# The first pair of the down projection ahead of the second attention's values, in a kernel of two attentions and a gated feed-forward block

## The chip, the cores and the metric

The kernel runs on one core of a Trainium2 chip. The metric is the device time of one execution in microseconds (us); the time of a kernel is the median of its runs.

## What is computed

Sixteen blocks of 128 rows with 256 features go through a cross attention and then a block of self attention and feed-forward, each added through a gate tanh(g). Cut to what matters:

```python
x = x + tanh(g_xattn) * xattn(layernorm(x), ctx, ctx, times, ...)   # 16 heads of 16, keys and values by one of 8 experts
x = x + tanh(g_ffn) * ffn(layernorm(x), ...)

def ffn(x, ...):                      # per block
    order rows by score x @ w_router; h = rmsnorm(x, g1)
    o = causal 16-head attention of h in that order
    x_attn = o @ W_out.T
    h2 = rmsnorm(x + x_attn, g2)
    return x + x_attn + (silu(h2 @ W1.T) * (h2 @ W2.T)) @ W3.T
```

The capacity of the router is 128, the number of rows of a block, so that no row is left out: the order only shapes the causal mask. The hidden width is 682, padded to 768, six chunks of 128. All of it is in float32, apart from masks and maxima, which TensorE handles in bfloat16.

## The kernel before, in words

A first part sorts the context's rows by expert and projects them to keys and values. Then comes a software pipeline over the 16 blocks, and the change lies in it. Step n works on four blocks at once: the first (cross) attention of block n, the second (self) attention of block n - 1, the feed-forward of block n - 2 and the storing of block n - 3. The flags of the class Parts (has.x, has.y, has.f, has.o, and has.next for block n + 1) say which of these a step has. A step with all of them is one of 2 to 15, where 15 lacks has.next. Step 16 is written out apart (last_y), and steps 17 and 18 have only the feed-forward and the store. Steps 3 to 14 run as a loop whose body has two steps.

Each engine has its own program of such steps, in an order written out by hand, and runs it strictly in that order. Engines wait for each other through counting semaphores. An instruction that waits holds up all that stands behind it on its engine.

In each attention the scores are built twice, once with the queries along the rows for the maxima and once turned for the exponentials. The banks sx[0..3] of PSUM hold the scores of the first attention, sy[0..3] those of the second. Apart from that, sy[1] takes the down projection in its lower half and the router scores in its upper half, sy[2] takes the output of the second attention and the turned h2, sy[3] the turned h, and sx[0] and sy[0] take the weighed values.

The lines of TensorE (PE in the trace) that matter here, in the order of a step:

- L912, project: queries and keys of the second attention of block n - 1.
- L939, turn_max: the maxima of the first attention turned.
- L1090: the router scores turned. It waits for out_ready, since the output of an earlier block must have been read from sy[1].
- L919, turn_onto: h2 turned; it waits for h2_ready.
- L933, products: the second pass of the first scores, with L946, subtract_max, behind it. Then L925, masks of the second scores, and L933 again: the second scores, called Py in the prediction. Those wait for two masks that ScalarE fills into the banks (L715).
- L974, ff_up(0); L953, weigh_values of the first attention; L1125, values of block n - 1; L919, the next keys; L974, ff_up(1); L961, mix_heads of the first attention; L939, L933 and L946 for the second attention's second pass; L974, ff_up(2).
- L891, turn: the turned h of the first attention's result.
- L953, weigh_values of the second attention, which waits for all four exponentials of ScalarE (probsy_ready, L710) and is called V. ScalarE makes them in the order of banks 3, 1, 0, 2 (Y_EXPS).
- L982, ff_down(0), called FD0; L933, first_scores of block n + 1, called P, which wait for four masks filled by ScalarE (filledx1); L982, ff_down(1), FD1; L961, mix_heads of the second attention, whose stationary operand is V's result after the division; L982, ff_down(2), FD2.

Full-array matmuls appear as 128*128 in the trace. products and subtract_max use four row tiles of the array at once (32*128), weigh_values four column tiles (128*32).

VectorE (DVE) runs, from V on: swiglu(2) with L1423 last; divide, which opens with the transpose L1347 and ends with L1362; then, in the next step, reduce_max of the new first scores (L1333, three banks), residual2 (L1396), the fourth bank, ask_rms (L1399), split_max (L1339), finish (L1430, the output of a block, out_ready), normalise_x2 (L1408, h2_ready), and rank_masks (L1388 to L1392), which makes the masks of the second scores. POOL takes the root that normalise_x2 needs (L578). In the trace the tensor tile_ctx stands for hidden, silu, h2, y_out and other late tensors that share its memory, w_pad for w1_pad, w2_pad and w3_pad, bank for any bank of PSUM.

Of the kernel before, what the change touches and what calls it, by code (L numbers as in the profile page):

```python
# [29 lines left out]
G = 4  # L30
# [66 lines left out]
def build(nc, x, ctx_in, ctx0_t, times, times_t, bucket, bucket_t, pad, pad_t, g_x, g_f, wq, wkv, wo, bo,  # L97
          w_router, wqkv_t, wout_t, g1, g2, w1t, w2t, w3t, out):
    stack = ExitStack()
    with stack:  # L100
# [6 lines left out]
        def sem(name):  # L107
            return stack.enter_context(nc.semaphore(name))
# [283 lines left out]
        probsy_ready = sem("probsy_ready")  # L392
# [11 lines left out]
        out_ready = sem("out_ready")  # L404
# [453 lines left out]
        def _(pe):  # L858
# [29 lines left out]
            def turn(dst, src):  # L888

                for k in range(KC):  # L890
                    ins = pe.transpose(dst[:, k * P:(k + 1) * P], src[:, k * P:(k + 1) * P], ident[:, :])  # L891
                return ins
# [57 lines left out]
            def weigh_values(bk, v, probs):  # L950
                for c in range(C):
                    for g in range(G):
                        ins = pe.matmul(bk[SLOT * g:SLOT * g + SLOT, c * P:(c + 1) * P],  # L953
                                        v[:, (H // KC) * (c // 2) + 2 * g + c % 2, :],
                                        probs[:, g, c, :], start=(c == 0), stop=True, skip_group_check=True)
                return ins
# [21 lines left out]
            def ff_down(i, m):  # L978
                pe.wait_ge(hidden_ready, 3 * m + i + 1)
                for j in range(2):  # L980
                    n = 2 * UP_HOME[i] + j
                    ins = pe.matmul(sy[1][:, 0:D], hidden[:, n * P:(n + 1) * P], w3_pad[:, n, :],  # L982
                                    start=(i + j == 0), stop=(i == 2 and j == 1), skip_group_check=True)
                return ins
# [91 lines left out]
            def step(n, p, full=False):  # L1076
                has = Parts(n, full)
# [75 lines left out]
                if has.x:  # L1153
                    pe.wait_ge(h_ready, n + 1)
                    if has.y:
                        pe.wait_ge(probsy_ready, G * n - 3)
                    turn(sy[3], h).then_inc(h_in_psum, 1)
                if has.y:
                    pe.wait_ge(probsy_ready, G * n)
                    pe.wait_ge(vy_ready, n)  # L1160
                    weigh_values(sy[0], vy, probsy).then_inc(pvy_ready, 1)
                if has.f:
                    if not has.y:
                        pe.wait_ge(out_ready, n - 2)
                    ff_down(0, n - 2)
                if has.next and has.y:
                    first_scores(n, has.f)
                if has.f:
# [43 lines left out]
            def last_f(n, p):  # L1212
# [8 lines left out]
                ins.then_inc(ff_ready, 1)  # L1221

            pipeline(pe, step, last_y, last_f)


# [403 lines left out]
```

## Time and profile before

| | |
|---|---|
| median of 3 runs | 459.45 us (457.94 to 459.56) |
| the profiled execution, its own time | 458.69 us |
| its span in the trace | 456.9 us |
| outside the span | 1.8 us |
| TensorE clock granted | 1.0 of full speed |
| busy: PE / DVE / ACT / POOL | 430.0 / 334.9 / 276.8 / 184.7 us |
| one step in the middle (L1090 at 275.50, then at 297.30) | 21.8 us |

The times of the engines overlap, so they don't add up to the span. PE is the matmuls, PEld the loads of the stationary operand, which mostly lie beneath the matmul before. The end of a matmul is modelled, and its record overlaps the next by a little; the distance between starts is what it takes of the queue.

### The profile page before, as it was taken

To read this page: it belongs to the slowest core of one execution; us is meant where nothing else is said; L and a number is where in the kernel's file an instruction comes from. 1 tells how busy PE (TensorE), PEld (TensorE's weight loads), DVE (VectorE), ACT (ScalarE), POOL (GpSimd) and SP (SyncE) were. 2 spreads that over 40 slices of the span, in tenths; PEclk is the share of its full clock that TensorE was granted. 3 is DMA by queue.
4 is the path that set the end of the run, shared out by engine and by line. 5 is a ranking of instruction groups with operands and counts; after the bars stand their busy time and mean duration, and the time that the engine had idled before them with its cause. 6 is when DMAs were issued, how large, how long until landed. Compare 5 with 4: busy or idle time off the path is not lost.

```text
span 456.9 us, 11780 instructions
## 1 busy us (share of the span) xinstructions
PE 430.0 (94%) x4153; PEld 324.9 (71%) x4153; DVE 334.9 (73%) x968; ACT 276.8 (61%) x587; POOL 184.7 (40%) x396
## 2 busy tenths in 40 slices
PE   2989999988899999999999999999999999999897
PEld 1445454975587878787878887878787787878576
DVE  6615578266787978787879787979797887878553
ACT  1033444556676777767677777676777677765231
POOL 6478607742533434243434343433343434320200
PEclk9999999999999999999999999999999999999999
DMA  6759973700001010101000000000010101000000
GB/s 199 252 162 361 255 240 117 241 24 13 24 13 48 3 48 1 46 9 37 23 23 23 23 23 23 23 23 26 20 34 11 34 11 46 0 14 1 12 1 24
DMA packets 18737, 28.73 MB, mean 63 GB/s; under 512 B 3310, under 2 KB 11032, under 8 KB 18712
## 3 DMA queue, kind: packets, MB, share of 16 engines
q1 hardware_dynamic: 15160, 21.18, 13.4%
q0 software_dynamic: 2256, 6.82, 5.7%
q10 hardware_dynamic: 1296, 0.41, 0.4%
q8 instruction: 15, 0.25, 0.2%
q14 instruction: 10, 0.08, 0.1%
HBM read 18.57 MB, written 7.86 MB: 58 GB/s over the span
## 4 chain that ended last, share of the span: by engine, by line
PE 80%; DVE 6%; ACT 5%; issue 4%; DMA 3%; POOL 2%; SPq 0%; POOLq 0%
PE bank L974 17%; PE bank L933 12%; PE bank L982 10%; PE bank L903 8%; PE bank L953 7%; PE bank L912 7%; PE bank L961 6%; PE bank L1125 3%; PE bank L869 3%; ACT bank L715 3%; PE bank L891 2%; DMA wkv_sb<-in_wkv 2%; PE bank L939 1%; DMA kv_raw<-kv_sorted,kv_index 1%; DVE shuty_t L1392 1%
## 5 line engine op out<-in xcount | busy, mean ns | idle before, releaser
L715 ACT ACTIVATE bank<-shut_now 128x512 f32<-128x512 bf16 x112 | 65.8, 600 | 56.2 <-DVE maxx_pad L1333 36.1
L974 PEld LDWEIGHTS bank<-tile_ctx,w_pad 128*128 128x128 f32 x704 | 82.2, 192 | 12.4 <-issue 7.2
L974 PE MATMUL bank<-tile_ctx,w_pad 128*128 128x128 f32 x704 | 89.5, 280 | 0.5 <-ACT tile_ctx L776 0.5
L1333 DVE TENSOR_REDUCE maxy_pad<-bank 128x4 f32<-128x512 f32 x64 | 39.8, 685 | 30.4 <-PE bank L933 30.4
L982 PE MATMUL bank<-w_pad,tile_ctx 128*128 128x256 f32 x192 | 51.3, 394 | 0.0
L1333 DVE TENSOR_REDUCE maxx_pad<-bank 128x4 f32<-128x512 f32 x64 | 41.0, 685 | 7.8 <-PE bank L933 6.9
L578 POOL TENSOR_TENSOR powy_out<-square,neg_half 128x2 f32<-128x2 f32 x16 | 11.5, 716 | 83.0 <-DVE square L1399 83.0
L903 PE MATMUL bank<-wkv_sb,tile_ctx_t 128*128 x88 | 41.7, 598 | 0.6 <-ACT tile_ctx_t L692 0.5
L982 PEld LDWEIGHTS bank<-w_pad,tile_ctx 128*128 128x128 f32 x192 | 34.2, 189 | 10.6 <-issue 7.1
L715 ACT ACTIVATE bank<-shuty_t 128x512 f32<-128x512 bf16 x64 | 38.0, 598 | 2.1 <-DVE maxy_pad L1333 1.7
L710 ACT ACTIVATE probsy<-bank 128x512 f32<-128x512 f32 x64 | 33.1, 602 | 6.7 <-PE bank L946 6.6
L568 POOL TENSOR_TENSOR split_held<-neg_half 1x1 f32<-1x1 f32 x64 | 14.9, 232 | 51.4 <-ACT kx_t L800 26.8
L710 ACT ACTIVATE probsx<-bank 128x512 f32<-128x512 f32 x64 | 32.8, 593 | 2.9 <-PE bank L946 2.9
L578 POOL TENSOR_TENSOR powh_out<-powh_in,neg_half 128x2 f32<-128x2 f32 x16 | 11.4, 710 | 50.8 <-DVE powh_in L1328 50.8
L912 PEld LDWEIGHTS bank<-h_t,wqkv_sb 128*128 128x128 f32 x256 | 31.0, 192 | 1.1 <-issue 0.3
L912 PE MATMUL bank<-h_t,wqkv_sb 128*128 128x128 f32 x256 | 31.3, 275 | 0.0
L1347 DVE STREAM_TRANSPOSE mixed_blocks<-bank 128x512 f32<-128x512 f32 x32 | 22.6, 705 | 8.8 <-PE bank L953 8.8
L1415 DVE SCALAR_TENSOR_TENSOR tile_ctx<-tile_ctx,bank 128x256 f32<-128x256 f32 x48 | 19.8, 413 | 8.4 <-ACT tile_ctx L723 8.4
L536 POOL DMA_INDIRECT tile_ctx<-in_ctx,tile_index x22 | 22.9, 1041 | 6.6 <-issue 6.0
L903 PEld LDWEIGHTS bank<-wkv_sb,tile_ctx_t 128*128 128x128 f32 x88 | 15.1, 190 | 12.4 <-issue 12.3
L560 POOL TENSOR_TENSOR kv_held<-neg_half 1x1 f32<-1x1 f32 x16 | 3.0, 185 | 49.6 <-issue 49.5
L933 PE MATMUL bank<-ky_split,qk_t 32*128 32x256 f32 x256 | 18.3, 400 | 4.5 <-ACT bank L715 3.5
(214 smaller groups left out, 913.9 us busy)
## 6 DMA issues: line engine op xcount, KB each, us to landing
wkv_sb<-in_wkv SPq DMA_DIRECT2D x8, 512.0 KB, 10.3
kv_sorted<-probsy SPq DMA_DIRECT2D x12, 256.0 KB, 6.4
kv_sorted<-w_pad SPq DMA_DIRECT2D x10, 256.0 KB, 3.4
out<-tile_ctx SPq DMA_DIRECT2D x16, 128.0 KB, 1.7
qx_t<-wkv_sb SPq DMA_DIRECT2D x15, 128.0 KB, 2.0
x_all<-in_x SPq DMA_DIRECT2D x3, 512.0 KB, 8.3
time_rows<-in_times SPq DMA_DIRECT2D x1, 960.0 KB, 5.5
wqkv_sb<-in_wqkv_t SPq DMA_DIRECT2D x1, 768.0 KB, 9.6
```

Of the source, the lines that this page charges most:

```text
L536: pool.indirect_dma_start(out=tile_ctx[:, i, :], out_offset=None, in_=ctx_in, in_offset=bass.IndirectOffsetOnAxis(ap=tile_index[:, i:i + 1 ...
L578: pool.tensor_tensor(dst[:, :], src, neg_half[:, :], ALU.pow).then_inc(done, 1)
L710: act.activation(probs[:, g, :, :], side[g][:, :].rearrange("p (c m) -> p c m", c=C), ACT.Exp, scale=SCALE).then_inc(done, 1)
L715: act.activation(bk[:, :].rearrange("p (c m) -> p c m", c=C), mask.unsqueeze(1).to_broadcast([P, C, P]), ACT.Copy, scale=NEG).then_inc(don ...
L903: ins = pe.matmul(banks[6 - i % 2][:, :], tile_ctx_t[i % 2][:, k, :], wkv_sb[:, k, bass.ds(expert, 1), :].rearrange("p a n -> p (a n)"), s ...
L912: ins = pe.matmul(dst[:, m * P:(m + 1) * P], w[:, k, m * P:(m + 1) * P], act_t[:, k, :], start=(k == 0 and m < clear), stop=(k == KC - 1), ...
L933: ins = pe.matmul(side[g][:, k * 2 * P:(k + 1) * 2 * P].rearrange("p (e m) -> p e m", e=2), a[rows, k, :], b[rows, k, :, :], start=False, ...
L953: ins = pe.matmul(bk[SLOT * g:SLOT * g + SLOT, c * P:(c + 1) * P], v[:, (H // KC) * (c // 2) + 2 * g + c % 2, :], probs[:, g, c, :], start ...
L961: ins = pe.matmul(dst, attn_t[:, k, :], w[:, k, :], start=(clear and k == 0), stop=(k == KC - 1), skip_group_check=True)
L974: ins = pe.matmul(bk[:, j * P:(j + 1) * P], w[:, k, c * P:(c + 1) * P], h2_t[:, k, :], start=(j + k == 0), stop=(k == KC - 1), skip_group_ ...
L982: ins = pe.matmul(sy[1][:, 0:D], hidden[:, n * P:(n + 1) * P], w3_pad[:, n, :], start=(i + j == 0), stop=(i == 2 and j == 1), skip_group_c ...
L1333: ins = dve.tensor_reduce(pad[:, :, g, 0], side[g][:, :].rearrange("p (c m) -> p c m", c=C), AX.X, ALU.max)
```

## The change

In the program of TensorE, ff_down(0) moves from behind weigh_values of the second attention to ahead of it. In the steps that have a second attention it now waits for two of its four exponentials, those of banks 3 and 1, since bank 1 is where the down projection goes. Behind it, weigh_values waits for all four, as before, and first_scores follows at once. The other engines' programs stay as they are, as do the steps 16 to 18.

```diff
                     turn(sy[3], h).then_inc(h_in_psum, 1)
+                if has.f:
+                    if has.y:
+                        pe.wait_ge(probsy_ready, G * n - 2)
+                    else:
+                        pe.wait_ge(out_ready, n - 2)
+                    ff_down(0, n - 2)
                 if has.y:
                     pe.wait_ge(probsy_ready, G * n)
                     pe.wait_ge(vy_ready, n)
                     weigh_values(sy[0], vy, probsy).then_inc(pvy_ready, 1)
-                if has.f:
-                    if not has.y:
-                        pe.wait_ge(out_ready, n - 2)
-                    ff_down(0, n - 2)
                 if has.next and has.y:
                     first_scores(n, has.f)
                 if has.f:
```

## Rows read from the trace of the kernel before

**Rows 1.** The page: busy shares, and the chain that ended last by engine.

```profile
PE 430.0 (94%) x4153; PEld 324.9 (71%) x4153; DVE 334.9 (73%) x968; ACT 276.8 (61%) x587; POOL 184.7 (40%) x396
...
PE 80%; DVE 6%; ACT 5%; issue 4%; DMA 3%; POOL 2%; SPq 0%; POOLq 0%
```

**Rows 2.** Timeline, PE, end of step 9: start us, duration us, work, [idle before].

```profile
282.74 0.38 PE L919 MATMUL bank<-ident,kv_raw 128*128 128x128 f32 x2
...
282.96 1.95 PE L974 MATMUL bank<-tile_ctx,w_pad 128*128 128x128 f32 x16
...
289.11 0.38 PE L891 MATMUL bank<-ident,h 128*128 128x128 f32 x2
...
289.45 1.08 PE L953 MATMUL bank<-probsy,vy 128*32 128x128 f32 x32
...
290.46 1.13 PE L982 MATMUL bank<-w_pad,tile_ctx 128*128 128x256 f32 x4
...
291.52 1.15 PE L933 MATMUL bank<-kx_split,qx_t 32*128 32x256 f32 x16
...
292.60 1.13 PE L982 MATMUL bank<-w_pad,tile_ctx 128*128 128x256 f32 x4
...
293.57 1.03 PE L961 MATMUL bank<-wout_sb,attny_t 128*128 128x256 f32 x4
...
294.43 1.03 PE L982 MATMUL bank<-w_pad,tile_ctx 128*128 128x256 f32 x4
...
295.29 1.95 PE L912 MATMUL bank<-h_t,wqkv_sb 128*128 128x128 f32 x16
```

**Rows 3.** Timeline, ACT, same stretch.

```profile
287.33 2.07 ACT L710 ACTIVATE probsy<-bank 128x512 f32<-128x512 f32 x4 [0.42 <-PE bank L946]
...
289.59 1.77 ACT L715 ACTIVATE bank<-shut_now 128x512 f32<-128x512 bf16 x3
```

**Rows 4.** Timeline, DVE, from step 9 into step 10.

```profile
290.30 0.42 DVE L1423 SCALAR_TENSOR_TENSOR tile_ctx<-bank,tile_ctx 128x256 f32<-128x256 f32 x1
...
290.64 0.71 DVE L1347 STREAM_TRANSPOSE mixed_blocks<-bank 128x512 f32<-128x512 f32 x1
...
292.74 1.89 DVE L1333 TENSOR_REDUCE maxx_pad<-bank 128x4 f32<-128x512 f32 x3
...
296.32 0.48 DVE L1430 SCALAR_TENSOR_TENSOR tile_ctx<-bank,gates,tile_ctx 128x256 f32<-128x256 f32 x1
296.84 0.35 DVE L1408 TENSOR_SCALAR tile_ctx<-tile_ctx,powy_out 128x256 f32<-128x256 f32 x1
...
297.61 0.35 DVE L1388 SCALAR_TENSOR_TENSOR tied<-bank,score,later 128x128 f32<-128x128 f32 x1 [0.42 <-PE bank L1090]
```

**Rows 5.** Timeline, start of step 10: PE, its weight loads and ACT.

```profile
297.30 0.28 PE L1090 MATMUL bank<-ident,score 128*128 128x128 f32 x1
297.30 0.25 PEld L919 LDWEIGHTS bank<-ident,tile_ctx 128*128 128x128 f32 x2
297.41 0.38 PE L919 MATMUL bank<-ident,tile_ctx 128*128 128x128 f32 x2
...
297.72 1.15 PE L933 MATMUL bank<-qx_split,kx_t 32*128 32x256 f32 x16
...
298.70 1.12 ACT L715 ACTIVATE bank<-shuty_l 128x512 f32<-128x512 bf16 x2
...
299.87 1.15 PE L933 MATMUL bank<-ky_split,qk_t 32*128 32x256 f32 x16 [0.25 <-ACT bank L715]
```

**Rows 6.** Waits over the span: us in total, times, longest us.

```profile
PEld bank L933 <- ACT bank L715: 11.4, 18, 0.8
...
DVE tied L1388 <- PE bank L1090: 5.9, 14, 0.4
```

**Rows 7.** Timeline, end of step 15 and start of the next.

```profile
423.22 0.73 PEld L961 LDWEIGHTS bank<-wout_sb,attny_t 128*128 128x128 f32 x4 [0.48 <-DVE attny_t L1362]
...
425.89 0.29 PE L1178 MATMUL bank<-ident,score 128*128 128x128 f32 x1 [0.67 <-DVE tile_ctx L1430]
```

## The prediction, made before the changed kernel was run

> **What bounds the kernel now.** I read the page first, then the timeline of one middle step queue by queue, then the table of waits, then the last full step. The page has TensorE busy for 94% of the span and in 80% of the chain that ended last [rows 1], so at first sight the kernel ends when TensorE runs out of work. That share is an average, though, and the change acts on one place, the end of each step. There the timeline of PE [rows 2] shows the turn of h (L891, 289.11), the values of the second attention V (L953, 289.45), the first pair of the down projection FD0 (L982, 290.46), the next first scores P (L933, 291.52), the second pair FD1 (292.60), the mix of the heads (L961, 293.57), the third pair FD2 (294.43), and step 10 opens with L912 at 295.29. No row of that stretch bears an idle time. V is released by the last of four exponentials, which end at 287.33 + 2.07 = 289.40 [rows 3], 0.05 ahead of V's start.
>
> The rows of VectorE [rows 4] are what I look at next, because V's result goes there. The division of the second attention opens with L1347 at 290.64, V having ended at 289.45 + 1.08 = 290.53. Behind it, in one queue, stand the maxima of the next first scores (L1333, 292.74), the output of an earlier block (L1430, 296.32) and the normalised h2 (L1408, ending at 296.84 + 0.35 = 297.19). None of these rows has an idle time before it; the first that has one is L1388, 0.42 behind L1090 of PE. PE needs h2 for L919, whose weight load begins at 297.30 and whose matmul begins at 297.41 [rows 5]. So h2 comes 0.11 ahead of its use: the queue of VectorE from the division of V to h2, 297.19 - 290.64 = 6.55 us long, is nearly a second critical path, though the chain of the page gives DVE only 6%. The one slack of PE nearby is ahead of the second scores Py (L933, 299.87), where PE idles 0.25 for two mask fills of ScalarE (298.70 + 1.12 = 299.82) [rows 5]. The waits table tells that it recurs in every step, as does the 0.42 of L1388 [rows 6].
>
> **The change part by part.** No instruction is added or taken away; in steps 2 to 15, 14 of them, FD0 moves ahead of V. No DMA and no instruction of SP or POOL moves.
>
> *The new wait of FD0* is for two of four exponentials instead of all. Half of 2.07 past 287.33 is 288.4 [rows 3], long before FD0's turn, and PE does not wait. FD0's own input was ready in either place. Cost nothing; should that cover go, all four end at 289.40, 0.07 after FD0 could start.
>
> *FD0 at its new place.* The turn's two transposes take 0.22 to the next plain matmul (L919 at 282.74, L974 at 282.96 [rows 2]), so FD0 starts at 289.33. A pair of the down projection takes 0.86 to its successor where both neighbours use the whole array (FD2, 294.43 to 295.29), 0.97 behind tiled work (FD1, 292.60 to 293.57) and 1.06 between two tiled groups (FD0, 290.46 to 291.52) [rows 2]. Going from tiled to whole thus costs 0.11 and from whole to tiled 0.09. At its new place FD0 has only the second: 0.95. V starts at 290.28 instead of 289.45, 0.83 later, and ends at 291.36.
>
> *V beside P.* No row shows work of 128x32 tiles followed by work of 32x128 tiles. V takes 1.01 to its successor before whole-array work (289.45 to 290.46) [rows 2]. Lower bound: no price for the switch, 0.09 less, 0.92. Upper bound: the 0.09 that entering a tiled group costs on top, 1.10. That is P at 291.20 to 291.38; I take 1.01, 291.29. The Trainium skill ("TensorEngine Tiling (Array Packing)", section Key Properties) says that going over to another tiling mode, not merely to another tile, drains the array. By that rule the pair V and P still pays for one switch, three switches are left of four, and PE's part would be the middle value rather than the lower one. It does not decide the forecast, since P has another bound: the third of its mask fills ends at 289.59 + 1.77 = 291.36 [rows 3], so P starts at about 291.39 whichever of these holds. PE gains 0.13 at P, 13 times (steps 2 to 14; step 15 has no next scores), 1.7 in all, if nothing else were late.
>
> *What is late next: the division.* It waits for V's end, 291.36, and starts some 0.03 later (L1388 starts 0.03 after L1090's end, 297.58 [rows 4, 5]), at 291.39, 0.75 later than 290.64. P ends at 291.39 + 1.15 = 292.54, before the maxima get their turn at 292.74 + 0.75 = 293.49, and the mix ends no later than before, so the queue runs on without a gap and without catching up: everything in it shifts by 0.75. POOL's root for h2 lies beneath L1430 and shifts with its input. L1430 ends at 296.80 + 0.75 = 297.55 and h2 at 297.94.
>
> *What waits for it.* PE reaches L919 0.13 earlier, but its weight load cannot begin before about 297.97 instead of 297.30: 0.67 later. Queued behind it are the second pass of the first scores (L933, 297.72), the masks and Py. PE's idle of 0.25 ahead of Py takes up that much, and Py starts 0.42 later. By the other route L1090 waits for the output of the earlier block (297.55), L1388 stands behind h2 in VectorE's queue and starts at 297.94, 0.33 later, and ScalarE's fills end 0.33 later: Py would start 0.33 later. The later route decides. The lower end for a step is 0.33, the upper 0.52 (handovers 0.1 slower than the 0.03 of the nearest row). I take 0.40, since steps alternate a little in their idle time. From Py to the next V, PE has no such slack, so the shift is not given back, and it is paid again in each step: 13 x 0.40 = 5.2.
>
> *Step 15.* Its mix already waits 0.48 for the division, and the transpose of the next step waits 0.67 for the output [rows 7]. There V's shift goes through whole, between 0.6 and 0.85: 0.75.
>
> **Sum:** 5.2 + 0.75 = 5.95. The profiled execution took 458.69, so it becomes 464.6. The median of the runs, 459.45, lies 0.76 above it; I put half of that on top: 465.0, 1.2% slower than the median. By the bounds, 13 x 0.33 + 0.6 = 4.9 to 13 x 0.52 + 0.85 = 7.6, and with both bases: 463.5 to 467.1.
>
> **The rivals.**
> 1. *TensorE alone is the bound* (faster). FD0 sheds the tiled work in front of it and the idle ahead of V: P at 291.29 instead of 291.52 gives 0.23 x 13 = 3.0, and 456 on the base of the median. For it speak 94% and 80% [rows 1]. It holds if VectorE's queue from L1347 to L1408 could start 0.75 later unnoticed; the rows leave it 0.11. Chance 0.08.
> 2. *The ledger is even.* PE gains 0.13 a step at P, and the late h2 is taken up by the idle ahead of Py and by a VectorE that runs denser than its rows tell; only step 15 and a few tenths stay: 459.5. It needs 0.4 us of slack a step that I don't find. Chance 0.08.
> 3. *Half the shift is taken up*, for instance because PE, waiting for h2, catches up on weight loads in the scores behind it: 0.2 x 13 + 0.75 = 3.4, 462.4. Chance 0.14.
> 4. *A second wait appears*: the mix, whose weights are V's quotient, stalls PE, and h2's delay comes on top, 0.6 to 0.7 a step: 13 x 0.65 + 0.85 = 9.3, 468.4. Against it: the quotients are through by 292.74, when the maxima start, 0.83 ahead of the mix at 293.57 [rows 2, 4], and they lose only 0.75 of that. Chance 0.10.
> 5. *The move is void*: V's wait for the exponentials was 0.05, so there is nothing to fill, and the order would not matter. It is part of rival 2 and gets no chance of its own.
> The forecast itself has 0.60.
>
> **How the numbers follow.** Half a percent, 2.3 us, is about what a measurement of this kernel can tell from no change. Slower by more than that: the forecast, rivals 3 and 4, 0.84. Within it: rival 2, 0.08. Faster: rival 1, 0.08. The range reaches from below rival 3 to rival 4: 461.0 to 468.2; it leaves out rivals 1 and 2 and the far end of 4.
>
> **What would show it.** Right: V starts about 1.2 behind the turn's start instead of 0.34; FD0 takes 0.95; P follows V by about 1.1; L1347 of the second attention bears an idle of 0.7 released by L953; PE bears an idle of some 0.6 ahead of L919, released by L1408 of VectorE; from one Py to the next it is about 22.2 instead of 21.8. Wrong: L1347 late but L919 with no wait (then VectorE had slack that I missed); P much later than 291.5 behind such a turn (then 128x32 and 32x128 side by side cost more than 0.1 over the rows); or a period below 21.8, by which TensorE alone is the bound.

## The result, and the profile after

The changed kernel takes 465.63 us in the median of 4 runs (464.35 to 466.83), against 459.5 for the kernel before (457.94 to 461.80, 4 runs). The two medians alone would give 1.013; the ratio on record is 1.012, 95% interval 1.009 to 1.015. The forecast was 465.0. The profiled execution took 466.83, its span 465.0. Lines of VectorE stand two higher than before (L1347 is now L1349). The page, parts 1 and 4:

```profile
PE 435.1 (94%) x4153; PEld 326.1 (70%) x4153; DVE 342.9 (74%) x968; ACT 277.7 (60%) x587; POOL 182.5 (39%) x396
...
PE 61%; DVE 16%; issue 11%; ACT 5%; POOL 3%; DMA 3%; DVEq 0%; SPq 0%; POOLq 0%; ACTq 0%
```

TensorE is busy for the same 94% as in [rows 1], in a kernel that got slower. What moved is the chain: VectorE holds 16% of it instead of 6%.

The timeline of the changed kernel, PE at the end of step 9, answers to [rows 2]:

```profile
294.27 0.38 PE L891 MATMUL bank<-ident,h 128*128 128x128 f32 x2
...
294.49 1.03 PE L982 MATMUL bank<-w_pad,tile_ctx 128*128 128x256 f32 x4
...
295.45 1.08 PE L953 MATMUL bank<-probsy,vy 128*32 128x128 f32 x32
...
296.58 1.15 PE L933 MATMUL bank<-kx_split,qx_t 32*128 32x256 f32 x16
...
297.65 1.13 PE L982 MATMUL bank<-w_pad,tile_ctx 128*128 128x256 f32 x4
...
298.62 1.04 PE L961 MATMUL bank<-wout_sb,attny_t 128*128 128x256 f32 x4
...
299.50 1.03 PE L982 MATMUL bank<-w_pad,tile_ctx 128*128 128x256 f32 x4
...
300.36 1.95 PE L912 MATMUL bank<-h_t,wqkv_sb 128*128 128x128 f32 x16
```

The order is as meant: the turn of h (294.27), FD0 (294.49), V (295.45), P (296.58). FD0 takes 0.96 to V, forecast 0.95. V starts 1.18 behind the turn's start instead of 0.34. ScalarE and VectorE of the same stretch, answering to [rows 3, 4]:

```profile
294.76 1.77 ACT L715 ACTIVATE bank<-shut_now 128x512 f32<-128x512 bf16 x3
...
295.46 0.43 DVE L1425 SCALAR_TENSOR_TENSOR tile_ctx<-bank,tile_ctx 128x256 f32<-128x256 f32 x1
...
296.60 0.72 DVE L1349 STREAM_TRANSPOSE mixed_blocks<-bank 128x512 f32<-128x512 f32 x1 [0.71 <-PE bank L953]
...
298.60 1.85 DVE L1335 TENSOR_REDUCE maxx_pad<-bank 128x4 f32<-128x512 f32 x3
...
302.03 0.48 DVE L1432 SCALAR_TENSOR_TENSOR tile_ctx<-bank,gates,tile_ctx 128x256 f32<-128x256 f32 x1
...
302.56 0.35 DVE L1410 TENSOR_SCALAR tile_ctx<-tile_ctx,powy_out 128x256 f32<-128x256 f32 x1
...
303.00 0.35 DVE L1390 SCALAR_TENSOR_TENSOR tied<-bank,score,later 128x128 f32<-128x128 f32 x1
```

The third mask fill of P ends at 294.76 + 1.77 = 296.53, P starts at 296.58, so ScalarE held it, as forecast. The division's first transpose, L1349, is now idle for 0.71 and released by V; it had none before. h2 (L1410) ends at 302.91, 8.64 behind the turn's start, where it was 297.19 - 289.11 = 8.08. The start of step 10, answering to [rows 5]:

```profile
302.63 0.13 PEld L1090 LDWEIGHTS bank<-ident,score 128*128 128x128 f32 x1 [0.27 <-issue]
...
302.66 0.29 PE L1090 MATMUL bank<-ident,score 128*128 128x128 f32 x1
...
302.96 0.20 PEld L919 LDWEIGHTS bank<-ident,tile_ctx 128*128 128x128 f32 x2 [0.20 <-DVE tile_ctx L1410]
...
303.19 0.94 POOL L574 TENSOR_SCALAR ky_split<-qk_t,parity 128x256 f32<-128x256 f32 x2
...
303.33 1.15 PE L933 MATMUL bank<-qx_split,kx_t 32*128 32x256 f32 x16
...
303.77 0.44 DVE L1394 TENSOR_TENSOR shuty_t<-others_b,shuty_l 128x128 bf16<-128x128 bf16 x1
...
304.12 1.34 DVE L1405 SCALAR_TENSOR_TENSOR tile_ctx<-tile_ctx,gates,x 128x256 f32<-128x256 f32 x1
304.24 1.12 ACT L715 ACTIVATE bank<-shuty_l 128x512 f32<-128x512 bf16 x2 [0.41 <-DVE shuty_t L1394]
304.27 0.92 POOL L574 TENSOR_SCALAR qy_split<-qk_t,parity 128x256 f32<-128x256 f32 x2
...
305.41 1.15 PE L933 MATMUL bank<-ky_split,qk_t 32*128 32x256 f32 x16 [0.18 <-ACT bank L715]
```

PE's L919 waits 0.20 for h2, less than I forecast, and L1090 in front of it waits too, which I had not forecast: 0.27 in the row of its weight load. The row names no releaser ("issue"). By the program L1090 waits for the scores, made long before, and for the output L1432, which ends at 302.03 + 0.48 = 302.51, 0.12 ahead of that load. Py starts 305.41 - 294.27 = 11.14 behind the turn, where it was 10.76 [rows 2, 5]. On the way, the mask L1394 takes 0.44 and the instruction behind it (L1405) 1.34, while POOL splits keys and queries (L574). The same work in the kernel before:

```profile
298.12 0.94 POOL L574 TENSOR_SCALAR ky_split<-qk_t,parity 128x256 f32<-128x256 f32 x2
...
298.38 0.28 DVE L1392 TENSOR_TENSOR shuty_t<-others_b,shuty_l 128x128 bf16<-128x128 bf16 x1
...
298.59 0.74 DVE L1403 SCALAR_TENSOR_TENSOR tile_ctx<-tile_ctx,gates,x 128x256 f32<-128x256 f32 x1
```

| stretch, cut at the starts of L1090 | before | after | difference |
|---|---|---|---|
| up to step 1 | 101.6 | 102.3 | +0.7 |
| step 1 | 20.8 | 22.4 | +1.6 |
| steps 2 to 14, up to step 15 | 283.9 | 288.9 | +5.0 |
| from there to the end | 50.6 | 51.4 | +0.8 |

Only the last two can be the change's, since the first steps run the same instructions. The start varies between profiled runs in any case: the experiments below reach step 1 between 101.4 and 104.1. The 1.6 of step 1 is TensorE's clock. The windows of the changed kernel there (us; busy time and count of PE, PEld, DVE, ACT, POOL; PEclk; DMA share; GB/s):

```profile
113.00:116.00 3.00, 1.38 (x22) 0.63 (x14) 2.07 (x7) 2.30 (x6) 2.02 (x5) 1.00 0.00 0
116.00:119.00 3.00, 2.90 (x35) 1.78 (x36) 1.73 (x6) 0.33 (x2) 1.84 (x4) 0.55 0.16 22
119.00:124.70 5.70, 4.93 (x43) 3.61 (x41) 4.44 (x13) 2.70 (x5) 0.57 (x1) 0.94 0.10 37
```

PE was busy for 1.38 of 3.0 us from 113 to 116, and then the granted clock was 0.55 in the mean of 3 us, mostly the lower of the two levels, 1.2 GHz. The profiled execution of the kernel before has the same lull, PE busy for 1.45 of 3.0 us from 112.3 to 115.3, and its clock stayed at 1.00 there and in the 3 us behind it, so the lull alone does not bring the dip. The dip is not of the change either: e5 below, with TensorE's order of before, shows the same 22.4 in step 1. Of the four runs of the changed kernel two had a mean clock of 0.996 (466.8 us) and two of 1.0 (464.4), and 16 of 35 runs of the kernel before had 0.996 too; against the medians of that kernel at the same mean clock, 460.6 and 459.1, the change costs 6.2 and 5.4.

### The profile page after: what moved, and what is told of

Same layout as the page of the kernel before. It is cut to its first block, busy times and chain, and to the rows that moved or that the text cites. A ratio compares the mean times of both kernels' runs of the same rounds, so it can differ in the third digit from the quotient of the medians.

```text
span 465.0 us, 11794 instructions
## 1 busy us (share of the span) xinstructions
PE 435.1 (94%) x4153; PEld 326.1 (70%) x4153; DVE 342.9 (74%) x968; ACT 277.7 (60%) x587; POOL 182.5 (39%) x396
## 4 chain that ended last, share of the span: by engine, by line
PE 61%; DVE 16%; issue 11%; ACT 5%; POOL 3%; DMA 3%; DVEq 0%; SPq 0%; POOLq 0%; ACTq 0%
PE bank L974 13%; PE bank L933 9%; PE bank L903 8%; PE bank L982 5%; PE bank L953 5%; PE bank L912 4%; PE bank L961 4%; PE bank L869 4%; ACT bank L715 3%; DVE maxx_pad L1335 3%; PE bank L1125 3%; DVE maxy_pad L1335 2%; PE bank L891 2%; DVE mixed_blocks L1349 2%; DMA wkv_sb<-in_wkv 2%
## 5 line engine op out<-in xcount | busy, mean ns | idle before, releaser
L982 PE MATMUL bank<-w_pad,tile_ctx 128*128 128x256 f32 x192 | 50.1, 387 | 0.0
L1349 DVE STREAM_TRANSPOSE mixed_blocks<-bank 128x512 f32<-128x512 f32 x32 | 22.7, 709 | 20.0 <-PE bank L953 20.0
L912 PEld LDWEIGHTS bank<-h_t,wqkv_sb 128*128 128x128 f32 x256 | 31.0, 192 | 1.0 <-issue 0.3
L912 PE MATMUL bank<-h_t,wqkv_sb 128*128 128x128 f32 x256 | 31.3, 276 | 0.0
L568 POOL TENSOR_TENSOR split_held<-neg_half 1x1 f32<-1x1 f32 x64 | 12.8, 200 | 43.6 <-ACT kx_t L800 26.9
L933 PE MATMUL bank<-ky_split,qk_t 32*128 32x256 f32 x256 | 18.3, 400 | 3.6 <-ACT bank L715 2.9
```

Source lines behind the costliest of these rows:

```text
L912: ins = pe.matmul(dst[:, m * P:(m + 1) * P], w[:, k, m * P:(m + 1) * P], act_t[:, k, :], start=(k == 0 and m < clear), stop=(k == KC - 1), ...
L933: ins = pe.matmul(side[g][:, k * 2 * P:(k + 1) * 2 * P].rearrange("p (e m) -> p e m", e=2), a[rows, k, :], b[rows, k, :, :], start=False, ...
L1349: mark(dve.transpose(mixed_blocks[:, :, :].rearrange("p h w -> p (h w)"), bk[:, :]))
```

## The experiments

The table gives, for a middle step of each profiled run, where each event lies behind the start of the turn of h (us), read from the starts of the records, which a hundredth of rounding can shift (the step from 9 to 10; its neighbours lie 0.1 to 0.3 later from h2 on, in turn, before and after alike, and in e4 0.4): V, the first transpose of the division, the end of h2, the first mask instruction (L1388 of before), the duration of the last mask instruction (L1392), the first fill that needs the mask, and Py. "Steps" is the time from L1090 of step 2 to that of step 15, 13 steps.

| run | V | division | h2 | mask | its last | fill | Py | steps | ratio, interval |
|---|---|---|---|---|---|---|---|---|---|
| before | 0.34 | 1.53 | 8.08 | 8.50 | 0.28 | 9.59 | 10.76 | 283.9 | |
| after | 1.18 | 2.33 | 8.64 | 8.73 | 0.44 | 9.97 | 11.14 | 288.9 | 1.012 (1.009 to 1.015) |
| e1 | 0.34 | 2.16 | 8.44 | 8.52 | 0.27 | 9.59 | 10.76 | 284.2 | 1.003 (1.001 to 1.005) |
| e2 | 0.75 | 1.92 | 8.24 | 8.48 | 0.28 | 9.56 | 10.74 | 283.8 | 1.002 (1.000 to 1.004) |
| e4 | 1.18 | 2.32 | 8.31 | 8.40 | 0.28 | 9.48 | 10.66 | 284.1 | 1.003 (1.001 to 1.005) |
| e5 | 0.34 | 1.53 | 8.08 | 8.50 | 0.28 | 9.59 | 10.76 | 283.9 | 1.001 (0.999 to 1.003) |
| e6 | 0.34 | 2.49 | 8.76 | 8.85 | 0.43 | 10.08 | 11.25 | 289.8 | 1.014 (1.011 to 1.018) |
| e8 | 2.04 | 3.19 | 9.50 | 9.58 | 0.44 | 10.83 | 12.00 | 299.1 | 1.036 (1.033 to 1.039) |
| e9 | 1.18 | 2.33 | 8.64 | 8.55 | 0.24 | 9.59 | 10.89 | 285.2 | 1.002 (1.000 to 1.004) |
| e10 | 0.34 | 1.52 | 8.08 | 8.50 | 0.28 | 9.59 | 10.76 | 283.9 | 0.998 (0.996 to 1.001) |
| e11 | 1.18 | 2.33 | 8.64 | 8.72 | 0.22 | 9.75 | 11.23 | 289.4 | 1.014 (1.012 to 1.017) |
| e14 | 0.74 | 1.93 | 8.23 | 8.47 | 0.28 | 9.56 | 10.73 | 283.7 | 0.998 (0.996 to 1.001) |

Theory A says that the loss comes through VectorE's queue, theory B that it is TensorE's own.

### e1: VectorE late, TensorE's order untouched

```diff
                     dve.wait_ge(pvy_ready, n)
+                    if has.x and has.f:
+                        mark(dve.transpose(spare[:, :], sy[0][:, :]))
                     divide(sy[0], attny_t, attny_ready)
```

> The kernel before, with TensorE's order untouched, and one more transpose of the weighed values into a spare buffer on VectorE ahead of each division of the second attention in steps 2 to 15 (a work of 0.71 us by L1347). Theory A (the loss comes through VectorE's queue from the division to h2): h2 0.7 later, less its 0.11 and the 0.25 of idle ahead of the second scores, some 0.35 a step, 13 x 0.35 + 0.7 in step 15 = 5.3, ratio about 1.011, with an idle of PE ahead of L919 released by h2. Theory B (the loss is TensorE's own, from the new order and its new neighbours, and VectorE has the slack): no more than 0.1 a step, ratio 0.999 to 1.003.

It came out at 1.003 (1.001 to 1.005), where theory A gave 1.011 and theory B at most 1.003. As the two theories stood, this run spoke for B. What its timeline shows led to the threshold by which A was mended, and the later runs put that to the test. The timeline (PE lines are one higher than before, and the added transpose is L1484, in front of L1348):

```profile
289.44 0.38 PE L892 MATMUL bank<-ident,h 128*128 128x128 f32 x2
...
290.98 0.71 DVE L1484 STREAM_TRANSPOSE tile_ctx<-bank 128x512 f32<-128x512 f32 x1
291.61 0.67 DVE L1348 STREAM_TRANSPOSE mixed_blocks<-bank 128x512 f32<-128x512 f32 x1
...
297.53 0.35 DVE L1409 TENSOR_SCALAR tile_ctx<-tile_ctx,powy_out 128x256 f32<-128x256 f32 x1
...
297.97 0.35 DVE L1389 SCALAR_TENSOR_TENSOR tied<-bank,score,later 128x128 f32<-128x128 f32 x1
...
300.21 1.15 PE L934 MATMUL bank<-ky_split,qk_t 32*128 32x256 f32 x16
```

The division is late by 2.16 - 1.53 = 0.63, and h2 ends at 297.88 instead of 8.08 behind the turn (297.52): 0.36 late, not 0.63. The queue is 6.27 us long here (291.61 to 297.88) and was 6.55. So 0.28 of it had been waiting that no row showed as idle: in the kernel before, L1333 started at 292.74, 0.07 behind P's end at 292.67, and L1396 at 294.63, 0.03 behind the mix's end at 294.60:

```profile
294.63 0.42 DVE L1396 TENSOR_TENSOR tile_ctx<-bank,y 128x256 f32<-128x256 f32 x1
```

And the 0.36 cost nothing: the mask starts at 8.52 instead of 8.50 and Py at 10.76, as before. From the division to the mask it takes 6.36 to 6.39 in e1, e6, e8 and the changed kernel alike, and before the mask started at 8.50, released by L1090. So lateness costs from 8.50 - 6.37 - 1.53 = 0.60 on. In these four runs the mask starts 0.33 to 0.34 behind the start of L1090, as it did before (0.31), so beyond the threshold the lateness reaches it over TensorE: the output of the earlier block ends late, L1090 waits for that output, and the mask for L1090. The 0.60 comes out by that route too. The output ended 0.50 ahead of L1090 before (296.80 to 297.30) and 0.15 ahead in the changed kernel (302.51 to 302.66); that leaves 0.35, and the waits inside the queue give 0.24 to 0.28 more. Of what e1 lost, 0.9 us lie in step 15 and 0.3 in the 13 steps.

### e2: half of the pair ahead

```diff
+                if has.f and has.y:
+                    pe.wait_ge(probsy_ready, G * n - 2)
+                    ff_down(0, n - 2, (0,))
                 if has.y:
...
-                    ff_down(0, n - 2)
+                    ff_down(0, n - 2, (1,) if has.y else (0, 1))
```

> Only the first of FD0's two matmuls goes ahead of the values; the second stays between the values and the next first scores. Theory A: the values start 0.40 later (0.34 of a step's turn becomes 0.22 + 0.43 + 0.09), the division 0.3 later, h2 0.3 later; L919 gets a wait of 0.2, and the idle of 0.25 to 0.33 ahead of the second scores takes that up, so a loss of 0 to 0.1 a step and 0.3 in step 15: ratio 0.999 to 1.003, since the cost has a threshold. Theory B: TensorE has as many changes between tiled and whole work as before and half the move, so half the loss, ratio about 1.006.

The division is 0.39 late and Py is not; the steps take 283.8, 0.1 less than before, and the end takes 0.4 more. The ratio, 1.002 (1.000 to 1.004), is in the range of theory A, and 1.006 is outside its interval: half of the move is not half of the loss.

### e4 and e5: a shorter division, with TensorE's order of after and of before

```diff
-                for k in range(KC):
+                for k in ks:
                     eight = slice(H // 2 * k, H // 2 * (k + 1))
...
-                for k in range(KC):
+                for k in ks:
                     dve.transpose(attn_t[:, k, :], ...).then_inc(done, KC // len(ks))
```

Here ks is only the first half for the second attention in steps 3 to 14, and both halves elsewhere. Both kernels thus leave out the division of half of the heads there and do not compute the full result.

> The changed kernel, where the division of the second attention in steps 3 to 14 does only the first of its two products and the first of its two closing transposes (half the heads are left out), which takes 0.5 us from VectorE between the values and h2. Theory A: h2 comes 0.25 instead of 0.75 later, the idle ahead of the second scores covers it, and 12 steps lose nothing: about 0.4 (step 2) + 0.75 (step 15) - 12 x 0.1 remain, ratio 0.998 to 1.002. Theory B: TensorE's order is that of the changed kernel, so ratio 1.010 to 1.012.

> The control for the run before this: the kernel before with the same shortened division. Both theories: VectorE is not what the second scores wait for in the kernel before, or by 0.1 a step at most, so ratio 0.996 to 1.000. If it falls by 0.3 a step or more (ratio under 0.992), a shorter division helps either order alike and the run of the changed kernel with it proves nothing for theory A.

e5, the control, did not move (283.9 in the steps, 1.001). e4 fell from 288.9 to 284.1 in the steps with TensorE's order as in the changed kernel, and most of what is left of its 1.003 is step 15 (51.4 to the end instead of 50.6). In e4 the steps take turns, Py at 10.66 and 11.04, where before it is at 10.76 and 10.94. That rules out theory B: the same order costs 0.2 us instead of 5.0 in the 13 steps once VectorE has 0.5 less to do in each.

### e6: VectorE later still

```diff
                     dve.wait_ge(pvy_ready, n)
+                    if has.x and has.f:
+                        mark(dve.transpose(spare[:, :], sy[0][:, :]))
+                        mark(dve.transpose(more[:, :], sy[0][:, 0:D]))
                     divide(sy[0], attny_t, attny_ready)
```

> The kernel before with TensorE's order untouched and two more transposes of the weighed values into spare buffers on VectorE ahead of each division of the second attention in steps 2 to 15, some 1.0 us in all, where the run with one had 0.63 us of lateness at the division and lost nothing per step, and the changed kernel has 0.80. Theory A2 (lateness of VectorE's queue costs beyond a threshold of about 0.6 us, one for one, and 0.15 us more once the mask of the second scores falls beneath POOL's work): division 1.0 late, masks 0.4 late, second scores 0.55 late, ratio 1.016 to 1.020. Theory B (the changed kernel's loss is TensorE's own order): the queue has slack, as the first run seemed to say, ratio under 1.006.

With TensorE's order untouched the loss is there: 1.014, 5.9 in the steps, Py 0.49 late, for a division that is 0.96 late. That is a little under the range of 1.016 to 1.020, which the interval, 1.011 to 1.018, overlaps, and far from theory B's. Beyond the threshold 0.96 - 0.60 = 0.36 remains, the mask is 0.35 late, and its last instruction takes 0.43 instead of 0.28.

### e8: two pairs ahead

```diff
+                if has.f and has.y:
+                    pe.wait_ge(probsy_ready, G * n - 2)
+                    ff_down(0, n - 2)
+                    ff_down(1, n - 2)
                 if has.y:
                     pe.wait_ge(probsy_ready, G * n)
...
-                if has.f:
+                if has.f and not has.y:
                     ff_down(1, n - 2)
```

> FD0 and FD1 both go ahead of the values of the second attention in steps 2 to 15. It doubles the move, and the next first scores now stand far behind their mask fills (2.3 behind the turn of h), so that the distance from the values to them shows what 128x32 beside 32x128 costs by itself. Theory A2: values 1.7 later than before, division 1.65 later, one for one beyond the threshold, 1.1 to 1.3 a step, ratio 1.034 to 1.042; the distance from values to first scores is 0.92 to 1.10, with 1.01 if the switch costs what other switches cost. Theory B (a price of the new neighbours, paid once a step whatever the lateness): ratio as in the changed kernel, 1.010 to 1.014, and the distance is 1.3 or more.

1.036, and Py 1.24 late for a division that is 1.66 late. The timeline of a middle step:

```profile
299.95 0.38 PE L891 MATMUL bank<-ident,h 128*128 128x128 f32 x2
...
300.17 1.89 PE L982 MATMUL bank<-w_pad,tile_ctx 128*128 128x256 f32 x8
...
301.99 1.08 PE L953 MATMUL bank<-probsy,vy 128*32 128x128 f32 x32
...
303.00 1.15 PE L933 MATMUL bank<-kx_split,qx_t 32*128 32x256 f32 x16
...
311.95 1.15 PE L933 MATMUL bank<-ky_split,qk_t 32*128 32x256 f32 x16 [0.17 <-ACT bank L715]
```

P now starts long behind its fills, and V, at 301.99, is followed by P at 303.00: 1.01, what V takes to its successor where that uses the whole array (289.45 to 290.46 [rows 2]). So 128x32 beside 32x128 costs what 128x32 beside whole-array work costs, neither more nor less. That agrees with the Trainium skill ("TensorEngine Tiling (Array Packing)", section Key Properties), by which going over to another tiling mode drains the array.

### e9 and e10: the output of the earlier block behind the masks

```diff
-                if has.o:
-                    finish(n - 3, 1 - p)
                 if has.f:
                     normalise_x2(n - 2)
                 if has.y:
                     rank_masks(n)
+                if has.o:
+                    finish(n - 3, 1 - p)
...
-                    at_least(pe, out_ready, n - 2)
                     pe.transpose(sy[1][:, D:D + P], ...)
...
                     add_mask(sy[3], shuty_l[:, :])
+                    at_least(pe, out_ready, n - 2)
                     add_mask(sy[1], shuty_l[:, :])
```

> The changed kernel with VectorE's output of the earlier block (0.48 us) moved from ahead of h2 to behind the masks of the second scores; TensorE then waits for that output only ahead of the mask that overwrites its bank. Nothing is left out. Theory A2: the queue from the division to the masks is 0.48 shorter, which takes back all of the lateness beyond the threshold; the second scores come as early as in the kernel before or 0.1 earlier, and only step 15 keeps its 0.8: ratio 0.998 to 1.002. Theory B: ratio stays at 1.010 to 1.012.

> The control for the changed kernel with the late output: the kernel before, with VectorE's output of the earlier block moved behind the masks in the same way. Theory A2: the division is on time there, so the queue was not what the second scores waited for, and nothing is gained beyond a tenth of a us a step; the mask of the bank that the output is read from may come 0.1 later. Ratio 0.996 to 1.003. If it gains 0.3 a step (ratio 0.991 or less), the late output helps any order and says nothing of the changed kernel's loss.

e9 takes back 3.7 of the 5.0 us in the steps: ratio 1.002. It did so by another way than the expectation had it. h2 itself came no earlier, since it then waited 0.51 for POOL's root, which the output had covered:

```profile
298.76 0.28 PE L1089 MATMUL bank<-ident,score 128*128 128x128 f32 x1
...
298.95 0.35 DVE L1410 TENSOR_SCALAR tile_ctx<-tile_ctx,powy_out 128x256 f32<-128x256 f32 x1 [0.51 <-POOL powy_out L578]
299.22 0.34 DVE L1390 SCALAR_TENSOR_TENSOR tied<-bank,score,later 128x128 f32<-128x128 f32 x1
...
300.16 0.48 DVE L1432 SCALAR_TENSOR_TENSOR tile_ctx<-bank,gates,tile_ctx 128x256 f32<-128x256 f32 x1
...
301.02 0.60 PE L925 MATMUL bank<-shuty_l,closed_b 128*128 128x512 bf16 x2
...
301.55 1.15 PE L933 MATMUL bank<-ky_split,qk_t 32*128 32x256 f32 x16
```

But the router scores' transpose (L1089 here) no longer waited for the output: it started 8.09 behind the turn instead of 8.39, and the mask came at 8.55, right behind h2, instead of 8.73. Its last instruction, at 0.24, lost little time beside POOL, the first fill came at 9.59, as in the kernel before, and Py at 10.89. The last 0.13 is not the fills', which end at 301.37. It is h2's: L919, L933, L946, L925 and Py follow each other on PE behind the late h2, and L925, the two masks, starts at 301.02, when the output L1432 is long through (300.64). So the route over L919, which the prediction took to be the one that decides, is worth 0.13 a step. e10, the control, gained nothing in the steps (283.9) and 1.0 at the end of the kernel: 0.998 (0.996 to 1.001). So the late output helps where the queue is late, and only there.

### e11: POOL's split waits for the mask

```diff
                     pool.wait_ge(qk_t_ready, n)
+                    pool.wait_ge(masksy_ready, n)
                     hold_split()
                     split(ky_split, ky_t).then_inc(ky_split_ready, 1)
```

> The changed kernel, where POOL's split of the second attention's keys waits for VectorE's mask of the second scores, so that the two no longer run at once. In the changed kernel that mask (two inputs, 128x128 bf16) takes 0.43 to 0.54 us and the instruction behind it 1.34, against 0.28 to 0.36 and 0.75 in the kernel before. If VectorE and POOL hold each other up there: the mask takes 0.23, ScalarE's fills and the second scores come 0.15 to 0.2 earlier, 2.3 us in all, ratio 1.006 to 1.009, unless the keys, split later, become what the second scores wait for. If the longer mask has another cause: its duration stays and the ratio is 1.011 or more.

The durations went as the first reading says, 0.22 and 0.48, and the first fill came 0.22 earlier. The time gained nothing, at 1.014: the exception that the expectation names came true, and Py waited for the keys instead.

```profile
302.56 0.22 DVE L1395 TENSOR_TENSOR shuty_t<-others_b,shuty_l 128x128 bf16<-128x128 bf16 x1
302.70 0.48 DVE L1406 SCALAR_TENSOR_TENSOR tile_ctx<-tile_ctx,gates,x 128x256 f32<-128x256 f32 x1
...
303.21 0.94 POOL L574 TENSOR_SCALAR ky_split<-qk_t,parity 128x256 f32<-128x256 f32 x2
...
304.29 1.15 PE L934 MATMUL bank<-ky_split,qk_t 32*128 32x256 f32 x16 [0.27 <-POOL ky_split L574]
```

So VectorE and POOL do hold each other up there. That the hold costs 0.15 a step in the changed kernel is read from the fills, not from a shorter time.

### e14: half of the pair, and the late output

The edits of e2 and e9 together, on the kernel before.

> The one combination that might beat the kernel before: half of FD0 ahead of the values (lateness 0.38 at the division, under the threshold) and the late output (0.48 less in the queue). Theory A2: below the threshold a shorter queue buys nothing, since the second scores are held by ScalarE's chain from the copy of queries and keys to the mask fills; ratio 0.997 to 1.004. If VectorE's queue still held the second scores there, 0.1 to 0.2 a step would come back: ratio 0.993 to 0.996.

0.998 (0.996 to 1.001), 283.7 in the steps, with Py at 10.73 as in e2: below the threshold a shorter queue bought nothing. No version was found that beats the kernel before beyond its interval.

## Why the prediction was right, and where it was not

**The places on TensorE** held: FD0 0.96 (0.95), V 0.84 later (0.83), P held by its fills, 1.01 for V beside P where nothing else holds P (taken 1.01, bounds 0.92 to 1.10).

**The new wait of FD0** cost nothing, as forecast.

**The queue of VectorE from the division to h2** was the right mechanism. The step that failed is "the queue runs on without a gap and without catching up: everything in it shifts by 0.75". The division was 0.80 late, h2 only 0.56. The two waits inside the queue, for P and for the mix, gave back 0.24: the maxima start 2.00 behind the division's start instead of 2.10, and L1398 (L1396 of before) 1.77 behind the maxima instead of 1.89. I had read rows without a bracket as work without waiting.

**What waits for it** failed in its choice of route. I took PE's wait for h2 as the one that decides (0.67 at L919, 0.42 at Py). L919's weight load came 302.96 - 294.27 = 8.69 behind the turn, where it was 8.19: 0.50 later, and PE's idle ahead of Py shrank but did not vanish. By e9, where that route alone was left, it makes Py 0.13 late. The route of the masks decided: the mask 0.23 late (forecast 0.33), and then 0.15 more that I did not have, since its last instruction met POOL's split. The mask itself was held by L1090 and not by its place behind h2: it starts 0.05 behind the end of L1090 (302.95), and 0.09 behind the end of h2, where in e9 it starts 0.08 ahead of that end. Two misses of opposite sign stand in one sum, so that from one turn to the next 0.37 to 0.46 more came out where 0.40 stood. That the numbers are so close is luck. The mean over the 13 steps is 5.0 / 13 = 0.39, with 0.2 in the first and in the last of them.

**Step 15** cost 0.8 (0.75): its mix waited 1.34 for the division instead of 0.48 [rows 7], and the shift went through to the next score transpose, which waits the same 0.67 for the output as before:

```profile
431.27 0.73 PEld L961 LDWEIGHTS bank<-wout_sb,attny_t 128*128 128x128 f32 x4 [1.34 <-DVE attny_t L1364]
...
433.94 0.30 PE L1180 MATMUL bank<-ident,score 128*128 128x128 f32 x1 [0.67 <-DVE tile_ctx L1432]
```

**The rivals.** TensorE alone as the bound is ruled out by e4, with e5, and by e6. "The ledger is even" describes e1, e2 and e4, where the lateness stays at the threshold or the queue is shorter; the changed kernel is 0.2 past it. "Half the shift is taken up" had a true part: 0.24 of 0.80 was, but in VectorE's queue and not by PE's weight loads, and 0.39 a step is twice its 0.2. A second wait at the mix is there in small, 0.15 in a middle step. No run tests what it costs; the next L912 still starts 6.09 behind the turn, where it was 6.18, so it took nothing from what PE had gained.

**The base.** 5.95 was forecast for the profiled execution, and 5.0 + 0.8 = 5.8 belongs to the change. The profiled one also has 1.6 of clock and 0.7 of its start. The lower bound in the prediction is a tenth off: 458.69 + 4.9 is 463.6, not 463.5.

## What to carry to other kernels

A result that another engine waits for should come before work that only fills its own engine's time: moving 0.84 us of filler ahead of V saved TensorE 0.1 at most up to P and cost 0.39 a step. Ask how late the consumer's queue may be before something waits for its end; measure it by making that queue late on purpose, as e1 and e6 do, since up to a threshold (0.60 here) the lateness is free. Beyond it, it costs one for one, and 0.13 to 0.18 us more once the consumer's work falls beneath another engine's (0.38 for 0.80 late, 0.49 for 0.96, 1.24 for 1.66). Rows that follow each other with no idle can still hide waits: compare each start with the end of its input on the other engine.

## What was not expected of the hardware

VectorE and POOL slow each other in SBUF. L1394 (two SBUF inputs) takes 0.22 alone (e11) and 0.24 to 0.54 beside POOL's split of keys; the 128x256 operation behind it, also with two SBUF inputs, takes 0.48 alone, 0.74 in the kernel before and 1.34 in the changed one, where it starts at 304.12 and ends at 305.46, behind POOL's splits (304.27 to 305.19). In the step from 9 to 10 of the kernel before, e1, e6, e9 and the changed kernel this operation ends 0.27 to 0.29 behind the end of a split, as if it got on only when POOL's split was through; how the two take turns is not shown. The output L1432, with one input in PSUM, takes its 0.48 beside the split of keys as well (e9). In the kernel before it was POOL that came second: its one-element L568 took 0.35 there instead of 0.19. This agrees with the Trainium skill ("GPSIMD Engine Reference", section 8, Key points), by which GpSimd shares its SBUF interfaces with VectorE and contends with instructions that have two SBUF inputs. And the dip of the clock in step 1, 1.6 us, came in some executions of either order of TensorE (the changed kernel, e5), behind 3 us in which PE was busy for 1.38 and 1.42; in the profiled execution of the kernel before, 1.45 of 3 us brought none. What decides between them stays open.
